# The fourth norm's sums, centring, squares and powers moved from behind the attention into its loop

**Trace summary.** How to read it: one execution, slowest core, us unless ns; L and a number is a source line. 1 busy time by engine, 2 the same in 40 slices (tenths; PEclk the granted TensorE clock), 3 DMA queues, 4 the chain that set the end, 5 groups by cost and what they waited for, 6 DMA issues and landing times.

```text
span 509.5 us, 7365 instructions
## 1 busy us (share of the span) xinstructions
PE 454.6 (89%) x2127; PEld 353.5 (69%) x2127; DVE 369.5 (73%) x657; ACT 309.8 (61%) x578; POOL 280.7 (55%) x217
## 2 busy tenths in 40 slices
PE   5768999896896989999999999999878994999995
PEld 3643699874386768878887888878567884666663
DVE  2263274758478979898989898989876668398665
ACT  3123314141535478777878787878788773688883
POOL 1200489530005058888989898898873005077664
PEclk9695999999656589999999999999999995999999
DMA  6995510130000068555445454451000000000001
GB/s 228 451 292 87 100 25 0 28 78 1 0 0 0 19 250 332 191 192 194 167 165 196 188 192 165 166 176 74 0 2 1 1 1 0 0 1 22 12 21 31
DMA packets 18671, 51.59 MB, mean 101 GB/s; under 512 B 4432, under 2 KB 13264, under 8 KB 14160
## 3 DMA queue, kind: packets, MB, share of 16 engines
q1 hardware_dynamic: 18352, 50.17, 29.2%
q10 hardware_dynamic: 288, 1.05, 0.6%
HBM read 47.28 MB, written 1.31 MB: 95 GB/s over the span
## 4 chain that ended last, share of the span: by engine, by line
PE 30%; issue 29%; POOL 20%; DVE 12%; ACT 5%; DMA 3%; POOLq 1%; SPq 0%; DVEq 0%; ACTq 0%
POOL hidl L1666 13%; PE ps L454 8%; POOL relwl L1718 6%; DVE hid L1448 2%; PE ps L686 2%; PE ps L540 2%; PE ps L677 1%; PE ps L552 1%; PE ps L425 1%; PE ps L529 1%; PE ps L506 1%; PE ps L401 1%; PE ps L392 1%; DMA xR<-in_x 1%; ACT hidh L985 1%
## 5 line engine op out<-in xcount | busy, mean ns | idle before, releaser
L1666 POOL TENSOR_TENSOR hidl<-hid,hidh 128x512 fp32r<-128x512 f32 x126 | 163.0, 1298 | 39.6 <-ACT hidh L985 31.9
L985 ACT ACTIVATE hidh<-hid 128x512 fp32r<-128x512 f32 x126 | 79.6, 631 | 39.9 <-DVE hid L1448 39.0
L1441 DVE TENSOR_TENSOR prod<-dsp,ps 128x512 f32<-128x512 f32 x128 | 87.9, 687 | 20.4 <-PE ps L570 8.0
L1448 DVE TENSOR_TENSOR hid<-prod,ps 128x512 f32<-128x512 f32 x128 | 86.9, 680 | 0.0
L964 ACT ACTIVATE ps<-ps 128x512 f32<-128x512 f32 x128 | 74.2, 580 | 0.0
L1653 POOL TENSOR_TENSOR small<-small 128x8 f32<-128x8 f32 x10 | 17.5, 1767 | 79.1 <-DVE small L1262 79.1
L1718 POOL TENSOR_TENSOR relwl<-relw,relwh 128x512 fp32r<-128x512 f32 x32 | 41.1, 1283 | 32.1 <-DVE relwh L1597 32.1
L565 PE MATMUL ps<-yS,W1h 128*128 128x512 f32 (+1 forms) x128 | 52.4, 409 | 1.9 <-ACT ps L964 1.9
L569 PE MATMUL ps<-yS,W2h 128*128 128x512 f32 (+1 forms) x128 | 50.9, 398 | 0.2 <-DVE prod L1441 0.2
L594 PE MATMUL ps<-hidh,W3hl 128*128 128x512 f32 x124 | 49.1, 396 | 1.8 <-POOL hidl L1666 1.8
L570 PE MATMUL ps<-yS,W2l 128*128 128x512 f32 (+1 forms) x128 | 50.7, 396 | 0.0
(11 more groups left out here) (263 smaller groups left out, 897.8 us busy)
## 6 DMA issues: line engine op xcount, KB each, us to landing
dsp<-dsp_rows SPq DMA_DIRECT2D x31, 1024.0 KB, 4.7
band_w<-in_band SPq DMA_DIRECT2D x1, 3584.0 KB, 20.3
band_w<-in_band SPq DMA_DIRECT2D x1, 2560.0 KB, 12.2
band_w<-in_band SPq DMA_DIRECT2D x1, 1536.0 KB, 6.6
late<-in_late SPq DMA_DIRECT2D x1, 1242.0 KB, 24.8
xR<-in_x ACTq DMA_DIRECT2D x2, 512.0 KB, 5.6
w1raw<-in_L_ffn_w SPq DMA_DIRECT2D x2, 512.0 KB, 27.6
w2raw<-in_L_ffn_w SPq DMA_DIRECT2D x2, 512.0 KB, 12.3
```

Source lines behind the costliest of these rows:

```text
L985: act.activation(hidh[e % 4][:, :], hid[e % 4][:, :], ACT.Copy).then_inc(S("hidh_sb"), 1)
L1441: TT(prod[e % 2][:, :], dsp[e // 4][:, e % 4, :], PS[2 + e % 2][:, :], ALU.mult).then_inc(S("prod_sb"), 1)
L1448: TT(hid[e % 4][:, :], prod[e % 2][:, :], PS[4 + e % 2][:, :], ALU.mult).then_inc(S("hid_sb"), 1)
L1666: TT(hidl[e % 4][:, :], hid[e % 4][:, :], hidh[e % 4][:, :].bitcast(F32), ALU.subtract).then_inc(S("hidl_sb"), 1)
```

**Old kernel.**

- time, median of 3 runs: 511.16 us
- time of the profiled execution: 511.31 us
- its span: 509.5 us
- TensorE matmul busy: 454.6 us (89%)
- VectorE busy: 369.5 us (73%)
- ScalarE busy: 309.8 us (61%)
- GpSimd busy: 280.7 us (55%)
- first exponential of the attention: at 384.6 us
- last `add_image` inside the attention's calls: ends at about 418.0 us

**Reference program.**

```python
def _ln_t(v, eps=1e-05):
    m = jnp.mean(v, axis=-1, keepdims=True)
    s = jnp.var(v, axis=-1, keepdims=True)
    return (v - m) / jnp.sqrt(s + eps)
...
energy = jnp.einsum('bqd,bkd->bqk', q, k)
att = jax.nn.softmax(energy, axis=-1) * scaling
out = jnp.einsum('bqk,bkv->bqv', att, v)
...
t = t + _L3_attn_ref(_ln_t(t), L3_attn_Wq, L3_attn_Wk, L3_attn_Wv)
t = t + _L3_ffn_ref(_ln_t(t), L3_ffn_Wr, L3_ffn_br, L3_ffn_W1, ...)
```

**Patch.** The sums over channels, the centring, the squares and the sums of squares of groups 0 to 2 go into the calls of `attend` for the images behind them (VectorE: `image_means` behind the second image, `centred_again` behind the third, `variance` behind the fourth; ScalarE: `square` behind the third). The powers follow on GpSimd as before, when the sums of squares are there. Group 3 stays behind the attention, as do all scalings and high and low parts, in a new order. The loops over `attend` on VectorE and ScalarE are written out. `v3`, the values, gets another place in memory, since `yhl` is now written while the last images are still weighed.

```diff
--- before.py
+++ after.py
@@ -238,7 +238,7 @@
         hid, hidh, hidl = four("hid", 4), four("hidh", 6, F32R), four("hidl", 2, F32R)
         moeC = at("moeC", [P, BANK], BASE + 5 * BIG + 4096)
 
-        v3 = big("v3", 2, [P, NBP, C])
+        v3 = big("v3", 6, [P, NBP, C])
         prob, probT = half("prob", 4), half2("probT", 4)
         zqh, zql = half("zqh", 5, F32R), half2("zql", 5, F32R)
         gw_hl, wvT_hl = sb("gw_hl", [P, 2, NE], F32R), sb("wvT_hl", [P, 2, C], F32R)
@@ -1055,6 +1055,8 @@
                         turned(n - 1, (m - 1) % 4, not (first and m < 3))
                     if m % 2 and not last:
                         project_high(i + 1, m // 2)
+                    if m == 2 and not first:
+                        square(4, i - 1)
 
             value_high(4)
             value_high(5)
@@ -1062,22 +1064,17 @@
             project_high(0, 1)
             value_high(6)
             value_high(7)
-            attend(0, True, False)
-            with act.Fori(1, B // 4 - 1) as i:
-                attend(i, False, False)
-            attend(B // 4 - 1, False, True)
+            for i in range(B // 4):
+                attend(i, i == 0, i == B // 4 - 1)
             turned(B - 1, 3, True)
 
-            square(4, 0)
-            square(4, 1)
-            square(4, 2)
-            square(4, 3)
             split_high(2, 0)
             split_high(2, 1)
+            square(4, 3)
+            split_high(2, 2)
             parts_out(2, 0)
-            split_high(2, 2)
+            split_high(2, 3)
             parts_out(2, 1)
-            split_high(2, 3)
             parts_out(2, 2)
             parts_out(2, 3)
             act.wait_ge(S("expert_sb"), 2)
@@ -1515,40 +1512,43 @@
                         project_low(i + 1, 0)
                     if not (first and m < 2):
                         add_image(n - 2, (m - 2) % 4)
+                    if m == 1 and not first:
+                        image_means(i - 1)
+                    if m == 2 and not first:
+                        centred_again(i - 1)
+                    if m == 3 and not first:
+                        variance(4, i - 1)
 
             for k in range(CHUNKS):
                 if k >= CHUNKS - 2:
                     project_low(0, k - CHUNKS + 2)
                 value_sum(k)
-            attend(0, True, False)
-            with dve.Fori(1, B // 4 - 1) as i:
-                attend(i, False, False)
-            attend(B // 4 - 1, False, True)
-
-            def centred_again(k):
-
+            means_at = {}
+
+            def image_means(k):
                 g = group(k)
                 dve.wait_ge(S("t_att"), 8 * k + 8)
                 RED(lmean[:, g], groups(t)[:, g], AX.X, ALU.add).then_inc(S("dve_wrote"), 1)
-                dve.wait_ge(S("dve_wrote"), step())
+                means_at[k] = step()
+
+            def centred_again(k):
+                g = group(k)
+                dve.wait_ge(S("dve_wrote"), means_at[k])
                 STT(groups(xc)[:, g], lmean[:, g].unsqueeze(2).to_broadcast([P, 8, C]), -1.0 / C, groups(t)[:, g], ALU.mult, ALU.add)\
                     .then_inc(S("ln_xc"), 1)
 
-            centred_again(0)
-            centred_again(1)
-            variance(4, 0)
-            variance(4, 1)
+            for i in range(B // 4):
+                attend(i, i == 0, i == B // 4 - 1)
+            scale(4, 0)
             add_image(B - 2, 2)
+            scale(4, 1)
             add_image(B - 1, 3)
-            centred_again(2)
+            image_means(3)
+            scale(4, 2)
             centred_again(3)
-            variance(4, 2)
-            scale(4, 0)
+            split_low(4, 0)
             variance(4, 3)
-            split_low(4, 0)
-            scale(4, 1)
             split_low(4, 1)
-            scale(4, 2)
             split_low(4, 2)
             scale(4, 3)
             split_low(4, 3)
```

**Outcome.** New time over old: 0.9912, so faster.

| | before | after |
|---|---|---|
| time, median | 511.16 us (5 runs, 509.62 to 511.81) | 506.11 us (5 runs, 505.43 to 507.20) |
| span of the profiled execution | 509.5 us | 503.7 us |
| first exponential of the attention | 384.58 | 381.37 |
| end of the last `add_image` inside the calls of `attend` | 418.07 | 419.13 |
| first matmul of the experts (L734) | 438.06 | 432.26 |

The ratio of the times is 0.9912, with a 95% interval of 0.9894 to 0.9931. In a later set of runs the changed kernel took 507.43 us and the kernel before 510.32 us (ratio 0.9933, 0.9906 to 0.9959).

What follows compares the result with a forecast made beforehand. The prediction took a ring of waits between engines to bound the attention and VectorE alone the stretch behind it. 3.3 us more inside and 6.3 us less behind gave -3.0 us: 508.2 us, range 506.0 to 511.0.

Steps and rivals of the forecast that it cites:

- The stretch behind: From the last add_image in the calls to the end of the last turned parts: 19.3 us becomes about 13, saving 6.3.
- The forecast's terms, 3, 2 and eight times 1.04: Behind the attention: TensorE starts at about 3 us, waits some 2 for low parts, then runs eight blocks of about 1.04.
- What the work costs inside: In the attention: three sums over channels (0.68 us each) and two sums of squares (about 0.8 each) add 3.6 us.
- The loops written out: In the attention: writing out the loops gives back perhaps 0.3 us, so the attention ends 3.3 us later.
- The sum: Whole kernel: 3.3 us more in the attention and 6.3 us less behind it give -3.0 us, 508.2 us.
- The way to the other side: Centrings and squares lengthen the attention (three times 1.3 us), group 3 ends last, only 3 us saved behind: 515 us.

Runs made afterwards that it cites:

- two experiments: The changed kernel with sums over channels behind the third image's maxima, alone (506.76 us) or with sums of squares of groups 0 and 1 one call later (506.81 us).

**Why the prediction was right, and where its steps were off.**

The main cause of the measured outcome: behind the attention VectorE no longer has to sum, centre and square-sum three of the four groups before TensorE can go on. The stretch from the last image added in the calls to the experts' first matmul fell from 19.99 to 13.13 us. That this is the norm's move, and not the written-out loops or the new place of the values, is shown by the kernels that did those alone: 19.97 us in both, and ratios of 0.9999 and 1.0001. That one group moved is not enough is shown by the kernel with group 0 alone in the attention: TensorE started as early, but the stretch took 19.02 us and the kernel 511.14 us, no less than 510.41 beside it. Two groups were not run.

**The stretch behind: forecast 6.3 us less, measured 6.9 (20.0 to 13.1).** The forecast counted to the end of the last turned parts, and by that end it is 19.3 to 12.1 us, 7.1 less. The mechanism held: the first scaling started 0.70 us behind the last `add_image`, and TensorE started 1.92 us behind it (forecast 3, before 9.49), waited 2.71 us (forecast 2) for low parts and ran its eight blocks at 1.04 to 1.11 us each. The forecast's terms, 3, 2 and eight times 1.04, make 13.3 us rather than its 13. Measured, the blocks took 7.5 us without the wait, as each starts some 0.17 us before the end of the one before. In this kernel TensorE then sets the pace. That is only just so, as the kernel with group 0 alone shows: with two groups' work more on VectorE the pace was its own again.

**The clock inside that saving.** TensorE starting 7.57 us earlier, less the wait of 2.71 us for low parts, is 4.9 of the 7.1 us. The other 2.3 us are TensorE's clock: before the change its first three blocks, behind an idle time of 7.51 us, took 2.07, 1.91 and 1.78 us instead of about 1.1 and 1.04, and all eight took 9.77 us. The forecast priced all eight at 1.04 us, so it counted on full clock without saying so. Both traces of the changed kernel had it (13.13 us each time). With the sums moved away from between `add_image` and the next maxima, the clock was low behind a wait of 2.64 us; with the sums of squares a call later besides, it was low from the first block on. There the stretch took 15.00 and 15.01 us. No run shows why the clock held in one order and not in the others; that part of the match is luck.

**What the work costs inside: forecast 3.6 us, measured 3.7.** Inside the attention the engines wait for each other in a ring: VectorE's maxima release ScalarE's exponentials, these release TensorE's turning and weighing, these release `add_image`, and the maxima of a later image stand behind that. The step was: sums over channels and sums of squares stand between `add_image` and the next even image's maxima and lengthen the ring in full, centrings and squares stand in slack. Against the kernel with the loops written out and nothing moved in, the attention grew from 34.04 to 37.76 us. A pair of images grew by 0.71 to 0.73 us with a sum over channels and by 0.78 or 0.79 us with a sum of squares. With the sums over channels put behind the maxima, the attention was 2.2 us shorter and pairs without other norm work were back at 4.37 us, so for these the place is the cause. For the sums of squares the place alone doesn't settle it: put into VectorE's idle time one call later, they left the attention at 35.31 us, since ScalarE's next copy then came late. The slack is limited (1.30 us of VectorE's idle time in a pair, and ScalarE's time to its next copy), and what it already holds decides what still fits.

**The loops written out: forecast 0.3 us back, so an attention 3.3 us longer; measured 4.3 longer.** This step was off. Written out, the loops gave 0.68 us back, but at the attention's start TensorE's clock was low in the trace, and maxima waited 3.44 us for it instead of 2.21. Together the attention went from 33.49 to 34.04 us with the loops written out alone. The clock had no term in the forecast.

**The sum: forecast -3.0 us, at 508.2 us; measured 506.11, and -2.6 us from the two stretches (+4.27 - 6.86).** The attention's miss of 1.0 us and the 0.6 us more saved behind it partly cancel, which is luck. The first set of runs gained 5.05 us, more than the change's own stretches give; the second 2.9. In the first trace 3.2 us lie ahead of the attention, where both kernels execute the same instructions, and 2.8 of them are TensorE's clock. Over eight traces the first exponential came between 381.4 and 384.6 us, early where the granted clock from 149 to 152 us was 1.00 and late where it was 0.50. The kernel with the loops written out had it at 382.3 us, and its ten runs gained nothing in the median; the one with the sums of squares a call later had it at 384.2 us and gained 3.6 us in the median of six runs, though the traced one was the slowest of them (507.73 us). So an early front needs no part of the norm's move, and the move doesn't bring it each time; how often each kernel has it was not counted. All five runs of the changed kernel's first set had a mean clock of 0.933 or 0.934; in the second set two had 0.934 (506.9 us) and two 0.927 (508.1 us). Why all five of the first set had the higher one wasn't found. The range of 506.0 to 511.0 held the time only just: the first set lies 2.1 us under the forecast for a reason that the forecast didn't have.

**The way to the other side** was that centrings and squares also lengthen the ring in full and that group 3's chain ends last behind the attention. In the changed kernel the centring only shortened VectorE's idle time, from 1.30 to 0.72 us. Group 3's chain did hold up VectorE, by 0.92 us for GpSimd's power, but TensorE still had blocks of the other groups to do.

**What to carry to other kernels.**

In this kernel, work moved from a serial stretch into a loop between engines was not paid by the loop's mean idle share but by its place. Behind the instruction that waits and ahead of the one that releases the others, it cost its full length (an instruction of 0.68 us cost 0.71 to 0.73). In front of the wait it was free until that one idle time (1.30 us) or the next engine's own slack was used up. Read one turn of the loop and subtract what each slot already holds. And a saving behind the loop comes only when the groups that follow are ready in time too: one group of four moved ahead let TensorE start 7.7 us earlier after the last `add_image` and gained nothing.

When spans differ, cut both traces at the same instructions first: 3.2 of the 5.8 us between these two lay where nothing had been changed. And look at the clock of the stretch before work is given the whole of a saving: 2.3 of the 7.1 us saved behind the attention were blocks that ran at full clock instead of half.

**What the runs showed of the hardware that was not expected.**

TensorE's clock takes different courses over the same instructions, and with it the times differ by about 1.8 us. Of the kernel before, executions with a mean clock of 0.917 or 0.918 took 511.5 us and those with 0.924 took 509.7 us. The filter matmuls, the same instructions in both kernels, took 0.63 us in one trace and 0.39 us in the other. The Trainium skill's page "TensorE: Matmul & The Clock Gate", in its part on the clock gate, says that the chip's watch over TensorE runs free of the kernel's start, so that the same kernel shows different numbers of slow matmuls. These two traces agree with that as far as they go; they lie in the middle of the kernel and not at its start.

The clock can also part at the attention's start. Windows of the kernel with `v3` moved alone and of that with the sums of squares a call later; they had their first exponential at 384.15 and 384.16 us:

```profile
core 0: us, PE busy (x) PEld busy (x) DVE busy (x) ACT busy (x) POOL busy (x), PEclk, DMA share, GB/s
382.00:385.00 3.00, 1.26 (x9) 1.02 (x8) 2.64 (x6) 2.59 (x7) 2.61 (x7) 1.00 0.01 3
385.00:388.00 3.00, 2.69 (x23) 2.63 (x23) 1.08 (x2) 2.41 (x9) 1.07 (x3) 1.00 0.00 0
```

```profile
core 0: us, PE busy (x) PEld busy (x) DVE busy (x) ACT busy (x) POOL busy (x), PEclk, DMA share, GB/s
382.00:385.00 3.00, 1.26 (x9) 1.01 (x8) 2.65 (x6) 2.60 (x7) 2.60 (x8) 0.94 0.01 3
385.00:388.00 3.00, 2.67 (x11) 2.51 (x12) 0.00 (x0) 2.29 (x8) 1.08 (x3) 0.50 0.00 0
```

TensorE was busy for 1.26 us in the window before in both, and then had full speed in one and half in the other. All six traces with written-out loops show this dip, with an early first exponential or a late one, and the two with loops don't. If chance alone picked which six of the eight dip, these six would come out once in 28 times. So written-out loops may well have a hand in it, by some 1.2 us; how was not found. Behind the attention two experiments took 15.0 instead of 13.1 us, for the most part by the low clock, and lost there 1.9 of the 2.2 and 2.5 us that they had gained in the attention.
